# Channel sums of an iterative factorization taken on TensorE alone, in a new order of the slots

### Which function is being tuned?

```python
def nnmf_conv(x, w):
    wp = jnp.abs(w)
    wp = wp / jnp.maximum(wp.sum(axis=(1, 2, 3), keepdims=True), EPS)
    wt = transpose_kernel(wp, HEADS)
    x = x / jnp.maximum(x.sum(axis=1, keepdims=True), EPS)
    h = jnp.full((x.shape[0], cout, x.shape[2], x.shape[3]), 1.0 / cout, x.dtype)
    def step(h, _):
        recon = conv2d(h, wt, HEADS)
        nu = x / jnp.maximum(recon, EPS)
        h = h * conv2d(nu, wp, HEADS)
        h = h / jnp.maximum(h.sum(axis=1, keepdims=True), EPS)
        return (h, None)
    h, _ = lax.scan(step, h, None, length=ITERS)
    return h
x_norm = layernorm_cf(x, g1, b1)
x = x + nnmf_conv(jnp.maximum(x_norm, EPS), Wc)
...
hid = jax.nn.gelu(yn @ w_fc1 + b_fc1, approximate=False)
y = y + (hid @ w_fc2 + b_fc2)
```

### What was edited?

The sum of h over the six groups is no longer begun by GpSimd: `sum_unit` takes the two groups of one unit each, on TensorE, and `acc` and GpSimd's `add` are gone. The lists of all engines have a new order, the DMA issues are dealt out anew between SyncE's and ScalarE's queues, `low` of unit 1 stands one slot earlier on VectorE, the warming matmuls of a slot go from seven to four (two before the sum of unit 2, two before the spreading), and the reload of each image of x2 is in four pieces. The load of xs is in three pieces per lane, each with a count on the semaphore of its unit.

```diff
...
 nk = [sb(f"nk{c}", [128, 2 * GROUPS, B_COLS], F16) for c in range(LANES)]
 yw = [[sb(f"yw{c}{p}", [128, 2, B_COLS]) for p in range(UNITS3)] for c in range(LANES)]
...
-acc = [sb(f"acc{c}", [128, A_COLS]) for c in range(LANES)]
...
-x_loaded = sem("x_loaded")
...
-summed, total, s_clamp, s_inv, s_spread = map(sem, ("summed", "total", "s_clamp", "s_inv", "s_spread"))
+total, s_clamp, s_inv, s_spread = map(sem, ("total", "s_clamp", "s_inv", "s_spread"))
...
 part_copied = [[[sem(f"copied{d}{c}{p}") for p in range(UNITS3)] for c in range(LANES)] for d in (0, 1)]
...
     for c in range(LANES):
...
-        sp.dma_start(xs[c][:, :, :], x_dram[c].rearrange("g p n -> p g n")).then_inc(x_loaded, 16)
+        for p in range(UNITS3):
+            sp.dma_start(xs[c][:, unit(p), :], x_dram[c, unit(p)].rearrange("g p n -> p g n")).then_inc(part_copied[0][c][p], 16)
...
-    def load_x2(e, m):
-        e.dma_start(lo.xt[m][:, :], x2_dram[m]).then_inc(lo.x_loaded[m], 16)
+    X2_PIECES, X2_FIRST = 4, 8
+
+    def load_x2(e, n):
+        m, part_ = divmod(n, X2_PIECES)
+        cols = slice(PIX // X2_PIECES * part_, PIX // X2_PIECES * (part_ + 1))
+        e.dma_start(lo.xt[m][:, cols], x2_dram[m][:, cols]).then_inc(lo.x_loaded[m], 16)
...
     def step(b):
-        skew_h_part(sp, at(b, 2), 1, 1, 0); skew_nu_part(sp, at(b, 1), 2, 1, 0); skew_h_part(sp, at(b, 2), 2, 0, 0)
-        skew_h_part(sp, at(b, 2), 2, 1, 0); skew_nu_part(sp, at(b, 0), 0, 0, 0); skew_nu_part(sp, at(b, 0), 1, 0, 0)
-        skew_nu_part(sp, at(b, 0), 0, 1, 0); skew_nu_part(sp, at(b, 0), 2, 0, 0); skew_h_part(sp, at(b, 1), 0, 0, 0)
-        skew_nu_part(sp, at(b, 0), 1, 1, 0); skew_h_part(sp, at(b, 1), 0, 1, 0); skew_h_part(sp, at(b, 1), 1, 0, 0)
+        skew_h_part(sp, at(b, 2), 1, 1, 1); skew_nu_part(sp, at(b, 1), 2, 0, 0); skew_nu_part(sp, at(b, 1), 2, 1, 1)
+        skew_h_part(sp, at(b, 2), 2, 0, 1); skew_h_part(sp, at(b, 2), 2, 1, 0); skew_h_part(sp, at(b, 2), 2, 1, 1)
+        skew_h_part(sp, at(b, 2), 2, 0, 0); skew_nu_part(sp, at(b, 0), 1, 0, 1); skew_nu_part(sp, at(b, 0), 0, 1, 0)
+        skew_nu_part(sp, at(b, 0), 0, 0, 1); skew_nu_part(sp, at(b, 0), 1, 1, 1); skew_nu_part(sp, at(b, 0), 1, 1, 0)
+        skew_h_part(sp, at(b, 1), 0, 0, 0); skew_h_part(sp, at(b, 1), 0, 0, 1); skew_h_part(sp, at(b, 1), 1, 0, 1)
+        skew_h_part(sp, at(b, 1), 0, 1, 1); skew_h_part(sp, at(b, 1), 1, 0, 0)
     for b in range(SLOTS + DEPTH):
...
-        if 6 <= b < 6 + NIMG:
-            load_x2(sp, b - 6)
+        if X2_FIRST <= b < X2_FIRST + NIMG * X2_PIECES:
+            load_x2(sp, b - X2_FIRST)
     for c in range(LANES):
...
-    def add(e, i, g):
-        need(e, h_raw, 3 * i + g // 2 + 1)
-        if g > 1:
-            need(e, summed, 3 * i + g - 1)
-        a, h = acc[lane(i)], hf[lane(i)]
-        e.tensor_tensor(a[:, :], (a[:, :] if g > 1 else h[:, 0, :]), h[:, g, :], ALU.add).then_inc(summed, 1)
-
-
-    @only
     def low(e, i, p):
...
     def step(b):
-        low(pool, at(b, 2), 2); add(pool, at(b, 1), 1); add(pool, at(b, 1), 2); add(pool, at(b, 1), 3)
-        low(pool, at(b, 1), 0)
+        low(pool, at(b, 2), 2); low(pool, at(b, 1), 0)
     for b in range(SLOTS + DEPTH):
...
     def step(b):
-        skew_h_part(act, at(b, 2), 1, 0, 1); split(act, at(b, 2), 2); skew_h_part(act, at(b, 2), 1, 1, 1)
-        skew_nu_part(act, at(b, 1), 2, 1, 1); skew_h_part(act, at(b, 2), 2, 0, 1); skew_h_part(act, at(b, 2), 2, 1, 1)
-        logarithm(act, at(b, 0), 0); nu_high(act, at(b, 0), 0); logarithm(act, at(b, 0), 1)
-        skew_nu_part(act, at(b, 0), 0, 0, 1); nu_high(act, at(b, 0), 1); skew_nu_part(act, at(b, 0), 1, 0, 1)
-        skew_nu_part(act, at(b, 0), 0, 1, 1); logarithm(act, at(b, 0), 2); nu_high(act, at(b, 0), 2)
-        skew_nu_part(act, at(b, 0), 2, 0, 1); split(act, at(b, 1), 0); skew_h_part(act, at(b, 1), 0, 0, 1)
-        skew_nu_part(act, at(b, 0), 1, 1, 1); split(act, at(b, 1), 1); skew_h_part(act, at(b, 1), 0, 1, 1)
+        skew_nu_part(act, at(b, 1), 2, 0, 1); split(act, at(b, 2), 2); skew_nu_part(act, at(b, 1), 2, 1, 0)
+        logarithm(act, at(b, 0), 0); nu_high(act, at(b, 0), 0); logarithm(act, at(b, 0), 1); nu_high(act, at(b, 0), 1)
+        skew_nu_part(act, at(b, 0), 0, 0, 0); skew_nu_part(act, at(b, 0), 0, 1, 1); skew_nu_part(act, at(b, 0), 1, 0, 0)
+        split(act, at(b, 1), 0); split(act, at(b, 1), 1); logarithm(act, at(b, 0), 2); skew_h_part(act, at(b, 1), 0, 1, 0)
+        nu_high(act, at(b, 0), 2); skew_h_part(act, at(b, 1), 1, 1, 0)
     for b in range(SLOTS + DEPTH):
...
     def weigh(e, i, p):
...
-            need(e, x_loaded, 16 * LANES)
+            need(e, part_copied[0][lane(i)][p], 16)
...
     def step(b):
-        low(dve, at(b, 2), 1); nu_low(dve, at(b, 1), 2); update(dve, at(b, 1), 1); weigh(dve, at(b, 0), 0)
-        weigh(dve, at(b, 0), 1); update(dve, at(b, 1), 2); residual(dve, at(b, 0), 0); nu_low(dve, at(b, 0), 0)
-        weigh(dve, at(b, 0), 2); clamp_sum(dve, at(b, 1)); invert_sum(dve, at(b, 1)); widen_inverse(dve, at(b, 1))
-        residual(dve, at(b, 0), 1); normalise(dve, at(b, 1), 0); nu_low(dve, at(b, 0), 1); normalise(dve, at(b, 1), 1)
-        update(dve, at(b, 0), 0); normalise(dve, at(b, 1), 2); residual(dve, at(b, 0), 2)
+        nu_low(dve, at(b, 1), 2); weigh(dve, at(b, 0), 0); update(dve, at(b, 1), 1); weigh(dve, at(b, 0), 1)
+        residual(dve, at(b, 0), 0); update(dve, at(b, 1), 2); nu_low(dve, at(b, 0), 0); residual(dve, at(b, 0), 1)
+        clamp_sum(dve, at(b, 1)); invert_sum(dve, at(b, 1)); widen_inverse(dve, at(b, 1)); nu_low(dve, at(b, 0), 1)
+        normalise(dve, at(b, 1), 0); normalise(dve, at(b, 1), 1); weigh(dve, at(b, 0), 2); normalise(dve, at(b, 1), 2)
+        update(dve, at(b, 0), 0); low(dve, at(b, 1), 1); residual(dve, at(b, 0), 2)
     for b in range(SLOTS + DEPTH):
...
-            need(e, part_copied[d][c][p], 64 * turn(i))
+            need(e, part_copied[d][c][p], 64 * turn(i) + (16, 0)[d])
...
-        need(e, part_copied[d][c][p], 64 * turn(i) + 32)
+        need(e, part_copied[d][c][p], 64 * turn(i) + (48, 32)[d])
...
-    def sum_sofar(e, i):
-        need(e, s_clamp, i)
-        need(e, summed, 3 * i + 3)
+    def sum_unit(e, i, p, warm=0):
+        if p == 0:
+            need(e, s_clamp, i)
+        need(e, h_norm, 3 * i)
+        keep_warm(e, PS[:, 1, 256:512], warm)
+        need(e, h_raw, 3 * i + p + 1)
...
-        for t in range(POS_TILES):
-            e.matmul(SUMS[:, PIXELS * t:PIXELS * t + PIXELS], acc[lane(i)][:, 128 * t:128 * t + 128], blk[:, :], start=t == 0, stop=False, skip_group_check=True)
-
-    @only
-    def sum_up(e, i):
-        need(e, h_raw, 3 * i + 3)
-        e.sem_inc(go, 1)
-        for g in (4, 5):
+        for g in (2 * p, 2 * p + 1):
...
-                mm = e.matmul(SUMS[:, PIXELS * t:PIXELS * t + PIXELS], hf[lane(i)][:, g, 128 * t:128 * t + 128], blk[:, :], start=False, stop=g == 5, skip_group_check=True)
-        mm.then_inc(total, 1)
+                mm = e.matmul(SUMS[:, PIXELS * t:PIXELS * t + PIXELS], hf[lane(i)][:, g, 128 * t:128 * t + 128], blk[:, :], start=g == 0 and t == 0, stop=g == 5, skip_group_check=True)
+        if p == UNITS3 - 1:
+            mm.then_inc(total, 1)
...
     def step(b):
-        recon_mm(pe, at(b, 0), 0, 0); corr_mm(pe, at(b, 1), 1, 1); recon_mm(pe, at(b, 0), 0, 1)
-        recon_mm(pe, at(b, 0), 1, 0); recon_mm(pe, at(b, 0), 1, 1); corr_mm(pe, at(b, 1), 2, 1)
-        recon_mm(pe, at(b, 0), 2, 0); sum_sofar(pe, at(b, 1)); recon_mm(pe, at(b, 0), 2, 1); sum_up(pe, at(b, 1))
-        spread_inverse(pe, at(b, 1), 7); corr_mm(pe, at(b, 0), 0, 0); corr_mm(pe, at(b, 0), 0, 1)
-        corr_mm(pe, at(b, 0), 1, 0); corr_mm(pe, at(b, 0), 2, 0)
+        recon_mm(pe, at(b, 0), 0, 0); recon_mm(pe, at(b, 0), 0, 1); recon_mm(pe, at(b, 0), 1, 0)
+        recon_mm(pe, at(b, 0), 1, 1); corr_mm(pe, at(b, 1), 2, 0); corr_mm(pe, at(b, 1), 2, 1); sum_unit(pe, at(b, 1), 1)
+        sum_unit(pe, at(b, 1), 2, 2); recon_mm(pe, at(b, 0), 2, 0); spread_inverse(pe, at(b, 1), 2)
+        recon_mm(pe, at(b, 0), 2, 1); corr_mm(pe, at(b, 0), 0, 0); corr_mm(pe, at(b, 0), 0, 1)
+        corr_mm(pe, at(b, 0), 1, 0); corr_mm(pe, at(b, 0), 1, 1); sum_unit(pe, at(b, 0), 0)
     for b in range(SLOTS + DEPTH):
...
     def residual(b, p, t, v):
-        need(e, s_x_loaded[2 * p + v], 16 * (t + 1))
+        need(e, s_x_loaded[2 * p + v], 64 * (t + 1))
...
```

### What did one profiled run look like?

One profiled execution on the slowest core, in us unless ns is written; L12 is line 12 of the kernel. 1 busy time (PEld: TensorE's weight loads), 2 busy tenths in 40 slices (PEclk: granted clock), 3 DMA queues, 4 the chain that ended last, 5 costly groups with the idle time before them and its releaser, 6 DMA issues.

```text
span 1102.3 us, 24909 instructions; the slowest of 8 cores (1082.6 to 1102.3 us)
## 1 busy us (share of the span) xinstructions
PE 936.5 (85%) x9601; PEld 669.1 (61%) x9601; DVE 846.3 (77%) x1409; ACT 454.9 (41%) x685; POOL 383.9 (35%) x396
## 2 busy tenths in 40 slices
PE   2799898897389879899999989888889898897697
PEld 1344343343277767777777777777777776776233
DVE  7765678985478877788888788888888776886266
ACT  2454443323134433344444344444444433442563
POOL 6644343321023332333333333333333332332067
PEclk9789898999599998999999899999999988998689
DMA  3222010120434454444454444444444433445301
GB/s 54 23 58 65 8 51 8 38 55 14 109 105 136 131 147 123 120 131 136 131 140 135 112 127 133 128 131 131 126 129 133 135 102 95 130 130 135 62 15 43
DMA packets 124340, 107.83 MB, mean 98 GB/s; under 512 B 38169, under 2 KB 119865, under 8 KB 124226
## 3 DMA queue, kind: packets, MB, share of 16 engines
q1 hardware_dynamic: 77186, 62.66, 24.2%
q10 hardware_dynamic: 47040, 43.59, 12.0%
HBM read 7.48 MB, written 6.60 MB: 13 GB/s over the span
## 4 chain that ended last, share of the span: by engine, by line
PE 53%; DVE 26%; DMA 7%; issue 6%; ACT 3%; POOL 2%; ACTq 1%; SPq 0%; DVEq 0%; POOLq 0%
PE nn_P L468 10%; PE nn_P L469 9%; PE at_PC L1299 7%; PE nn_P L487 6%; DVE lo_hf L419 5%; PE nn_PS L507 4%; DMA nn_hk<-nn_hs 3%; DVE nn_ns L383 3%; PE nn_PS L517 3%; DVE lo_hf L395 2%; PE nn_PS L499 2%; DVE nn_yw L370 2%; DMA nn_nk<-nn_ns 2%; PE nn_P L488 2%; PE at_PL L1311 2%
## 5 line engine op out<-in xcount | busy, mean ns | idle before, releaser
L299 POOL TENSOR_TENSOR nn_hs<-lo_hf,nn_hs 128x512 f16<-128x512 f32 x96 | 123.8, 1289 | 445.1 <-ACT nn_hs L329 445.1
L487 PE MATMUL nn_P<-nn_nk,ho_stage 128*64 128x256 f16 x1800 | 235.7, 276 | 39.5 <-DVE lo_hf L395 17.4
L468 PE MATMUL nn_P<-nn_hs,fw_w 128*64 128x256 f16 x1728 | 237.3, 276 | 31.7 <-DMA nn_hk<-nn_hs 14.0
L469 PE MATMUL nn_P<-nn_hk,fw_w 128*64 128x288 f16 x1728 | 258.3, 293 | 0.0
L488 PE MATMUL nn_P<-nn_ns,ho_stage 128*64 128x256 f16 x1800 | 238.7, 278 | 0.0
L487 PEld LDWEIGHTS nn_P<-nn_nk,ho_stage 128*64 128x64 f16 x1800 | 186.9, 110 | 70.1 <-issue 62.4
L316 ACT ACTIVATE nn_yy<-nn_yw 128x612 f32<-128x612 f32 x150 | 106.5, 710 | 258.9 <-DVE nn_yw L370 247.2
L468 PEld LDWEIGHTS nn_P<-nn_hs,fw_w 128*64 128x64 f16 x1728 | 171.7, 110 | 66.8 <-issue 60.5
L488 PEld LDWEIGHTS nn_P<-nn_ns,ho_stage 128*64 128x64 f16 x1800 | 186.8, 110 | 0.5 <-issue 0.2
L370 DVE SCALAR_TENSOR_TENSOR nn_yw<-nn_P,nn_xs 128x612 f32<-128x612 f32 x150 | 118.6, 791 | 75.3 <-PE nn_P L469 65.3
L469 PEld LDWEIGHTS nn_P<-nn_hk,fw_w 128*64 128x64 f16 x1728 | 174.1, 111 | 1.0
(11 more groups left out here) (233 smaller groups left out, 1331.3 us busy)
## 6 DMA issues: line engine op xcount, KB each, us to landing
nn_nk<-nn_ns ACTq DMA_DIRECT2D x300, 76.5 KB, 2.4
nn_nk<-nn_ns SPq DMA_DIRECT2D x300, 72.2 KB, 2.0
nn_hk<-nn_hs SPq DMA_DIRECT2D x288, 72.0 KB, 2.1
nn_hk<-nn_hs ACTq DMA_DIRECT2D x288, 68.0 KB, 2.3
xn_scratch<-ho_xb SPq DMA_DIRECT2D x12, 153.0 KB, 3.7
nn_xs<-xn_scratch SPq DMA_DIRECT2D x2, 918.0 KB, 8.1
at_x<-in_x SPq DMA_DIRECT2D x4, 384.0 KB, 4.0
x_scratch<-ho_x SPq DMA_DIRECT2D x8, 192.0 KB, 2.4
```

Of the source, the lines that this page charges most:

```text
L299: e.tensor_tensor(hs[lane(i)][:, part(p, 1), 0:A_COLS], hf[lane(i)][:, unit(p), :], hs[lane(i)][:, part(p, 0), 0:A_COLS], ALU.subtract).th ...
L468: e.matmul(out[LOWER, 1:BC, rows_of(a)], w1[:, wp, a, g, LOWER], straight, start=new, stop=False, skip_group_check=True)
L469: mm = e.matmul(out[UPPER, :, rows_of(a)], w1[:, wp, a, g, UPPER], skewed, start=new, stop=False, skip_group_check=True)
L487: e.matmul(out[LOWER, :], w2[:, wp, a, g, LOWER], blocks(nk)[:, 0:AC, rows_of(a)], start=new, stop=False, skip_group_check=True)
```

### How fast was the old version?

| | before |
|---|---|
| median of 3 runs | 1108.24 us (1099.95 to 1113.74) |
| the profiled execution's own time | 1104.1 us |
| its span, slowest of 8 cores | 1102.3 us (1082.6 to 1102.3) |
| TensorE matmul busy | 936.5 us, 85% |
| VectorE busy | 846.3 us, 77% |
| ScalarE busy | 454.9 us, 41% |
| GpSimd busy | 383.9 us, 35% |
| mean granted TensorE clock, by core | 0.939 to 0.958 |
| chain that ended last | PE 53%, DVE 26%, DMA 7%, issue 6% |

### What happened to the run time?

The edit cost 1.0% of the run time.

The changed kernel takes 1120.46 us (median of 4 runs, 1120.16 to 1124.5) against 1105.59 us before: a ratio of 1.0105, 95% interval 1.0053 to 1.0156. It is about 1% slower, where 1083 us had been forecast. A time given here is the median of all runs of a kernel, while a ratio compares only those in the faster of two states that executions of one kernel fall into (in the slower one the cores of a die show a lower granted clock). The profiled execution's spans are 1098.5 to 1118.3 us by core, with granted clocks of 0.946 to 0.963.

What follows compares the result with a forecast made beforehand. Fifty factorization slots were taken as bounded by TensorE, VectorE close behind. A slot going from 13.43 to 12.9 us, 50 times, gave -26 us and 1083 us, within 1055 to 1120; 0.48 for faster by over 2%.

Steps and rivals of the forecast that it cites:

- The step that failed: Factorization slot: following the new order gives about 12.9 us against 13.43, limited by VectorE's and TensorE's turns; -26 us over 50 slots.
- TensorE's work and its waits: Slot of the kernel before: convolutions near 8.0 us plus sums, warming and spreading make 11.1 us; some 2.3 us are waits.
- The price of the sums: TensorE, each slot: sum passes from 12 to 24 add about 1.5 us, three warming matmuls fewer save 0.4; 1.1 us added.
- The copy of h under 4.1 us of matmuls: Behind the spreading: normalise, split and skewing copy of h, 2.75 us, hide under about 4.1 us of TensorE work, before 3.1.
- The strongest way to the other side: Rival: waits stay, 1.1 us a slot lands whole on TensorE, 55 us, giving 1163 us; slower by over 2% had 0.15.
- GpSimd's additions: GpSimd's part of the sum of h: not on the chain, so their absence gives little by itself.
- the pieces of the x2 reload: Reload of x2 images in pieces: worth nothing the forecast could size.

### Why was the prediction wrong?

The forecast was 1083 us, by a slot of 12.9 us; the kernel takes 1120.46 us, 1.0105 times the time before. A slot, timed from one reciprocal of a sum to the next where TensorE had its full clock (a full-clock slot), went in the median from 13.54 to 14.32 us, and the mean of all slots from 14.21 to 14.54 us.

**The main cause.** The new deal of DMA issues makes TensorE wait for copies whose data were there long before they were issued. The second copy of unit 0's high part of nu has its data 11.1 us into the slot and is issued at 14.12 us, since SyncE's list has it behind a copy that needs unit 1's high part (there at 12.86 us) and a copy that needs unit 0's low part. TensorE waited 0.55 us a slot for it at the correlation of unit 0, where it had waited 0.00 before. With that copy moved ahead of those two in its list, and nothing else changed, the kernel took 1094.87 us, 0.9935 times the time before, and a full-clock slot 13.72 us; with one copy of h moved to ScalarE's queue as well it took 1082.75 us, 0.9724 times the time before, and a slot 13.60 us. The longer slot is thus shown to come from the place of two issues.

**The step that failed** is "I follow the new order to about 12.9 us a slot, limited by VectorE's and TensorE's turns". The turns of the engines were followed, the two lists of DMA issues were not: each copy was taken to start when its data are there. The diff showed SyncE with 17 issues of a slot's copies and ScalarE with 7, and the entry for the high part behind the one for the low part. VectorE was no limit either: from 450 to 900 us it was busy for 355.1 us after and 376.7 us before, at the same granted clock of 0.98.

**TensorE's work and its waits** were mis-sized. The forecast had 11.1 us of work and 2.3 us of waits in a slot of before. Over the full-clock slots of that kernel TensorE is busy for 12.45 us and idle for 1.41 us in the mean. The term that was off is the convolutions, forecast at 8.0 us from 72 pairs at one start distance and measured at 9.6 us; the rest, sums, warming and spreading, is 2.9 us where 3.1 had been added up. So there was 0.9 us less of waiting to be won than assumed, and in the changed kernel TensorE is busy for 13.06 us, more than the whole slot of 12.9 us. That the kernel with the two copies moved takes 1082.75 us, almost the 1083 us forecast, is luck: its slot is 13.60 us.

**The price of the sums** was right for the passes and too high for the change. With the sums alone put on TensorE, in the order of before and with all seven warming matmuls, it is busy 1.36 us longer a slot, where 1.5 had been forecast. With the whole change it is busy 0.6 us longer, where 1.1 had been forecast. With the sums of before put back into the changed kernel it is busy for 11.92 us, 0.5 us less than in the kernel before; of that the three warming matmuls are about 0.4.

**The copy of h under 4.1 us of matmuls** held in part. TensorE's wait at unit 0's reconstruction, which needs these copies, was 0.14 us a slot before and is 0.23 us in the changed kernel; with the two copies moved it is 0.01 us.

**The strongest way to the other side** was that the waits stay and the added work lands whole on TensorE, 1163 us. With the sums alone in the order of before it happens: the slot grew by 1.31 us and the kernel took 1194.55 us, the clock falling as well. By the totals of the two traces, 0.6 us more of work and 1.26 us of idle time where there had been 1.41, the changed kernel looks like that too, at a smaller size. But with the sums of before put back into it the slot stayed at 14.34 us and the kernel at 1118.98 us: TensorE's idle time rose from 1.26 to 2.34 us, by what its work shrank. So as the issues are dealt the new order takes in the sums almost for nothing, and the time is lost on the issues. Whether the sums would be free with the two copies moved wasn't tried.

**GpSimd's additions** gave little by their absence, as forecast: with them gone and the sums on TensorE in the order of before, the slot grew by 1.31 us for 1.36 us more of TensorE's work. From the kernel before to the changed one `low` on GpSimd went from 1289 to 1161 ns and `nu_low` on VectorE from 819 to 790 ns. Nothing tells the pieces of the x2 reload apart; they weren't tried by themselves.

On queues, the Trainium skill says (DMA: Bandwidth & Descriptors, "Issuing engines are not separate DMA queues") that initiating DMAs on several engines at once only saves the sequencer's time to initiate them. Here an issue takes 0.46 to 0.6 us in most cases and a copy 2.0 to 2.3 us to land, and the copy of nu, moved up in the same queue, went out at 11.27 instead of 14.12 us; so what the list waits for ahead of an issue counted for more than the issue. The Trainium skill (DMA: Bandwidth & Descriptors, "Anatomy of one DMA — SWDGE (gpsimd) path") has semaphore waits happen on the issuing sequencer before dispatch. The trace shows the same on SyncE's queue: in one slot the copy went out at 627.30 us, right behind the one that waited for `nu_low` and was issued at 626.67.

### What carries over to other kernels?

Follow every DMA list like an engine: for each copy write down when its data are ready and when it is issued, and ask what the entries ahead of it wait for. Where work is taken off or put on an engine that is busy for 90% of the time, look first whether it closes a cycle of copies as long as the slot, for then less work only becomes more waiting: 12 passes fewer left the slot here at 14.34 us. A change of order and of issues is best tried in its parts: here the place of two of a slot's 24 issues decided whether the whole was 1% slower or 2.8% faster than before. And set a median beside the mean: the usual slot of that faster kernel is no shorter than before (13.60 against 13.54 us), only its long slots are fewer and its clock is lower for less time.

### What did the runs show of the hardware that had not been expected?

With the sums alone on TensorE in the old order the granted clock fell: below full, that is at 1.2 GHz, for 134 us of a core's loop in the mean of eight cores, against 34 us before and 28 us with the whole change. Sixteen passes with 8 columns each stand there in a row (1.95 us), then eight matmuls of reconstruction and eight more passes; of 228 falls of the clock in the loop 109 are recorded 14 to 15 us after the slot's reciprocal, about the end of those passes and the warming matmuls behind. The changed kernel has as many passes, eight by themselves and sixteen with only two warming matmuls between (from 610.79 to 612.81 us), and its clock in the loop stayed as before. So sixteen passes close together are not enough by themselves; what lowers the clock wasn't found.
